# The layernorm inside a graph layer moved off TensorE, its time-step product to VectorE, and the end of a chunk's sum into the scan's PSUM bank

## What was changed

The layernorm of layer 0 is computed with the nodes on the partitions: gcn becomes four products with the activations as weights, DVE adds the bias, applies relu and takes the statistics, ACT normalises, DVE transposes 32x32 squares, and 16 small ACT copies put the squares in place. The centring of w_in by a product is gone, and so are the products "cen" and "var". DVE writes dt into its PSUM banks, ACT copies it to SBUF, and DVE, not POOL, forms dt*u from the banks. In the last unit of a chunk the product with C stays in p_h; DVE adds y to it and applies the gate, where POOL did both before. The state is not kept in the last chunk. The loads of x at the start are issued under other waits, the fill tiles between the steps of the first chunk are shared out anew, and "out" stands up to one unit earlier (after one block instead of two in the last chunk).

```diff
-FILL = {"gcn": 0, "cen": 1, "var": 3, "in_x": 7, "x_proj": 3, "dt": 18}
+FILL = {"gcn": 12, "in_x": 7, "x_proj": 3, "dt": 10}
...
 # PE
-                    pe.matmul(p_m[:, :], gcn_w, ax[:, n % 2, :], start=True, stop=True).then_inc(s_gcn, 1)
-                elif name == "cen":
-                    pe.wait_ge(s_hr, n + 1)
-                    pe.matmul(p_m[:, :], cen_w[:, :], hr[:, :], start=True, stop=True).then_inc(s_cen, 1)
-                elif name == "var":
-                    pe.wait_ge(s_sq, n + 1)
-                    pe.matmul(p_m[:, :], mean_w[:, :], sq[:, :], start=True, stop=True).then_inc(s_var, 1)
+                    for t in range(JT):
+                        last = pe.matmul(p_m4[:, t, :], ax[:, n % 2, P * t:P * (t + 1)], gcn_w, start=True, stop=True)
+                    last.then_inc(s_gcn, 1)
...
-                    pe.matmul(p_h[:, 0, :], cen_w[:, :], u[:, 0, :], start=True, stop=True).then_inc(s_wp, 1)
...
             block_part(AFTER_AT, 0, JT)
-            block_part(AFTER_AT + 1, 0, JT)
             step("out", NC - 1)
...
 # ACT
+                if name == "norm":
+                    act.wait_ge(s_hst, 2 * n + 2)
+                    act.activation(rstd[:, 2 + b, :], mv[:, 2 + b, :, 1], ACT.Ln, bias=eps_t[:, :]).then_inc(s_hrs, 1)
+                    act.wait_ge(s_hrs, 4 * n + 1)
+                    act.activation(rstd[:, 2 + b, :], rstd[:, 2 + b, :], ACT.Exp, scale=-0.5).then_inc(s_hrs, 1)
...
+                    for t in range(JT):
+                        last = act.activation(sq4[:, t, :], sq4[:, t, :], ACT.Identity,
+                                              bias=shift_h[:, t:t + 1], scale=rstd[:, 2 + b, t:t + 1])
+                    last.then_inc(s_norm, 1)
+                elif name == "moves":
+                    act.wait_ge(s_turn, n + 1)
...
+                    for q in range(P // Q if n else MOVES_0):
+                        for r in range(P // Q):
+                            last = act.activation(hr4[Q * r:Q * (r + 1), :, Q * q:Q * (q + 1)],
+                                                  turned[Q * q:Q * (q + 1), :, Q * r:Q * (r + 1)], ACT.Copy)
+                    last.then_inc(s_h, 1)
...
+                elif name == "dt_copy":
+                    for q, (g, bank) in enumerate(((1, p_two), (0, p_m))):
+                        act.wait_ge(s_dtsum, G * n + q + 1)
+                        act.activation(dt_[:, b, g, :], bank[:, :], ACT.Copy).then_inc(s_dt, 1)
...
 # DVE, last unit of a chunk
+                dve.tensor_tensor(p_h[:, :, :], p_h[:, :, :], both(spread_C[:, i % SLOTS_C, :]),
                                   ALU.mult).then_inc(s_cmul, 1)
+                dve.wait_ge(s_cmul, i + 1)
+                dve.wait_ge(s_acc, sums_of_y(i))
+                dve.tensor_tensor(p_h[:, :, :], p_h[:, :, :], y[:, b, :, :], ALU.add).then_inc(s_ysum, 1)
...
+                dve.tensor_tensor(y[:, b, :, :], p_h[:, :, :], gate[:, :, :], ALU.mult).then_inc(s_yg, 1)
...
-                if name == "var":
-                    dve.wait_ge(s_rs, n + 1)
-                    dve.tensor_tensor(hr[:, :], hr[:, :], p_m[:, :], ALU.mult).then_inc(s_h, 1)
+                if name == "stats":
+                    dve.wait_ge(s_gcn, n + 1)
+                    dve.scalar_tensor_tensor(out=p_m4, in0=gb_tiles, scalar=-1.0, in1=p_m4,
+                                             op0=ALU.mult, op1=ALU.max).then_inc(s_gb, 1)
+                    dve.wait_ge(s_gb, n + 1)
+                    dve.tensor_tensor(sq4, p_m4, gb_tiles, ALU.add).then_inc(s_relu, 1)
...
+                        last = dve.bn_stats(bn6[:, t, :], sq4[:, t, :])
...
+                        last = dve.bn_aggr(mv[:, 2 + b, t, :], bn6[:, t, :])
...
+                elif name == "turn":
+                    dve.wait_ge(s_norm, n + 1)
+                    wait(dve, s_h, n)
+                    dve.transpose(turned[:, :, :].rearrange("p t n -> p (t n)"), sq[:, :]).then_inc(s_turn, 1)
...
+                elif name == "dtu":
+                    dve.wait_ge(s_u, G * (n + 1))
+                    for q, (g, bank) in enumerate(((1, p_two), (0, p_m))):
+                        dve.wait_ge(s_dt, G * n + q + 1)
+                        dve.tensor_tensor(dtu[:, b, g, :], bank[:, :], u[:, g, :], ALU.mult).then_inc(s_dtu, 1)
...
 # POOL
-                if name == "dtu":
-                    pool.wait_ge(s_dt, G * (n + 1))
-                    pool.wait_ge(s_u, G * (n + 1))
-                    pool.tensor_tensor(dtu[:, b, :, :], dt_[:, b, :, :], u[:, :, :], ALU.mult).then_inc(s_dtu, 1)
-                elif name == "gate_y":
...
-                    pool.tensor_tensor(y[:, b, :, :], y[:, b, :, :], gate[:, :, :], ALU.mult).then_inc(s_yg, 1)
...
-                    if i:
+                    if unit:
                         add_product(i - 1)
```

More of the change, by code:

```diff
@@ L15 @@
 G = 2
+Q = 32
 S = 16
@@ L29 @@
 STAGES = 4
+MOVES_0 = 2
 WARM, WARM_W = 2, 256
@@ L163, in mlps @@
     if c < NC - 1:
-        return [(c - 1, (24, 26, 28, 30))]
-    return [(6, (6, 9, 12, 15)), (7, (24, 26, 28, 30))]
+        return [(c - 1, (25, 27, 29, 31))]
+    return [(6, (6, 9, 12, 15)), (7, (22, 24, 26, 28))]
 def chain_steps(c):
@@ L176, in chain_steps @@
     if c:
-        put(2, 0, "out", c - 1)
+        put(1, 1, "out", c - 1)
     for q, halves in mlps(c):
@@ L181, in chain_steps @@
     if c + 1 < NC:
-        at = tuple(2 * origin(c) + q - (c == 0) for q in (-1, 1, 2, 4, 9, 12))
-        for name, q in zip(("gcn", "cen", "var", "in_x", "x_proj", "dt"), at):
+        at = tuple(2 * origin(c) + q for q in (-2, 4, 9, 12))
+        for name, q in zip(("gcn", "in_x", "x_proj", "dt"), at):
             put(q // 2, q % 2, name, c + 1)
@@ L303, in two_layer_graph_kernel @@
         A = sb("A", [P, G, S])
-        mean_w = sb("mean_w", [P, P])
-        cen_w = sb("cen_w", [P, P])
+        turned = sb("turned", [P, JT, D])
+        nrstd_h = sb("nrstd_h", [P, JT])
+        nrstd = sb("nrstd", [P, JT])
+        shift_h = sb("shift_h", [P, JT])
         one_row = sb("one_row", [P, 1])
@@ L309, in two_layer_graph_kernel @@
         bm = sb("bm", [P, D])
+        gb = sb("gb", [P, D])
         scale1 = sb("scale1", [P, 1])
@@ L324, in two_layer_graph_kernel @@
         conv_b, D_skip, b1, b2 = w("conv_b"), w("D_skip"), w("b1"), w("b2")
+        sq4 = sq[:, :].rearrange("p (t n) -> p t n", t=JT)
+        hr4 = hr[:, :].rearrange("p (t n) -> p t n", t=JT)
         r4 = dbc[:, :].rearrange("p (t n) -> p t n", t=JT)
@@ L345, in two_layer_graph_kernel @@
         s_zero, s_A, s_idle = sem("s_zero"), sem("s_A"), sem("s_idle")
-        s_mean_w, s_cen_w, s_wx3, s_scales, s_one_row = (sem(n) for n in (
-            "s_mean_w", "s_cen_w", "s_wx3", "s_scales", "s_one_row"))
-        s_gw, s_bxzp, s_wp, s_win, s_bias = (sem(n) for n in ("s_gw", "s_bxzp", "s_wp", "s_win", "s_bias"))
+        s_wx3, s_scales, s_one_row = (sem(n) for n in ("s_wx3", "s_scales", "s_one_row"))
+        s_bxzp, s_win, s_bias = (sem(n) for n in ("s_bxzp", "s_win", "s_bias"))
         s_tile = [sem(f"s_tile{i}") for i in range(PIECES * JT)]
@@ L359, in two_layer_graph_kernel @@
         s_px, s_px2, s_ax, s_ax2 = (sem(n) for n in ("s_px", "s_px2", "s_ax", "s_ax2"))
-        s_gcn, s_hr, s_cen, s_sq, s_var, s_ln, s_rs, s_h = (sem(n) for n in (
-            "s_gcn", "s_hr", "s_cen", "s_sq", "s_var", "s_ln", "s_rs", "s_h"))
+        s_h0, s_gcn, s_gb, s_relu, s_hst, s_hrs, s_norm, s_turn, s_h = (sem(n) for n in (
+            "s_h0", "s_gcn", "s_gb", "s_relu", "s_hst", "s_hrs", "s_norm", "s_turn", "s_h"))
         s_xc, s_halo, s_xcopy, s_xcv, s_tap, s_conv, s_u = (sem(n) for n in (
@@ L365, in two_layer_graph_kernel @@
         s_dbcp, s_xpart, s_xsum, s_dbc = (sem(n) for n in ("s_dbcp", "s_xpart", "s_xsum", "s_dbc"))
[L366 to L370, removed]
+        s_dtp, s_abs, s_sp, s_dtsum, s_dt, s_dtu, s_yinit = (sem(n) for n in (
+            "s_dtp", "s_abs", "s_sp", "s_dtsum", "s_dt", "s_dtu", "s_yinit"))
+        s_ysum, s_yg, s_o, s_r, s_stats, s_rv, s_shift, s_x1 = (sem(n) for n in (
+            "s_ysum", "s_yg", "s_o", "s_r", "s_stats", "s_rv", "s_shift", "s_x1"))
         s_mm2, s_mr2, s_res0, s_res1, s_two_add = (sem(n) for n in ("s_mm2", "s_mr2", "s_res0", "s_res1", "s_two_add"))
@@ L425, in end_parts, with sums_of_y @@
             return [(k, slice(0, JT // 2)), (k + 1, slice(JT // 2, JT))]
+        def sums_of_y(i):
+            return (S - 1) * (i // S) + min(i % S + 1, S - 1) if i >= 0 else 0
         def layer_bank(l):
@@ L452, in _ @@
             sp_.dma_start(bm[:, :], bm_d).then_inc(s_consts_in, 16)
+            sp_.dma_start(gb[:, :], gb_d).then_inc(s_consts_in, 16)
             for k in range(NBLK):
@@ L507, in second @@
                         if unit > origin(chunk) and chunk + 1 < NC:
-                            pe.wait_ge(s_dt, G * (chunk + 1) + 1)
+                            pe.wait_ge(s_dtu, G * (chunk + 1) + 1)
```

(149 more changed lines are left out.)

34 lines of the change are left out of this document (14 added, 20 removed).

## The program it belongs to

```python
# layer 0, for 4096 nodes with 128 features
h = relu(adj @ x @ gcn_w + gcn_b)
h = (h - mean(h)) * rsqrt(var(h) + EPS) * ln_g + ln_b      # over the 128 features
xc, z = split(h @ w_in)                                    # 256 channels each
u = silu(causal_conv4(xc) + conv_b)
dbc = u @ w_xp
dt = softplus(dbc[:, :8] @ w_dt + b_dt);  B = dbc[:, 8:24];  C = dbc[:, 24:]
for each node t, in order:                                 # 16 states for each channel
    hst = exp(dt[t] * A) * hst + dt[t] * B[t] * u[t]
    y[t] = hst @ C[t]
y = (y + u * D_skip) * silu(z)
x1 = layernorm(x + y @ w_out)
# layer 1
out1 = mlp3(adj @ x1 * (2 + eps1), W1, b1);  out2 = mlp3(adj @ x2 * (2 + eps2), W2, b2)
out = layernorm(x1 + concat(out1, out2) @ Wm.T + bm)
```

## Baseline

| | |
|---|---|
| time, median of 3 runs | 820.49 us (820.03 to 822.79) |
| the profiled execution's own time | 821.7 us |
| its span in the profile | 819.9 us |
| PE busy | 805.8 us, 98% |
| POOL busy | 659.7 us, 80% |
| DVE busy | 599.7 us, 73% |
| ACT busy | 377.9 us, 46% |
| granted PE clock | 0.998 |

### Its profile

How to read it: one execution, slowest core, us unless ns; L and a number is a source line. 1 busy time by engine, 2 the same in 40 slices (tenths; PEclk the granted TensorE clock), 3 DMA queues, 4 the chain that set the end, 5 groups by cost and what they waited for, 6 DMA issues and landing times.

```text
span 819.9 us, 7302 instructions
## 1 busy us (share of the span) xinstructions
PE 805.8 (98%) x2078; PEld 365.8 (45%) x2078; DVE 599.7 (73%) x800; ACT 377.9 (46%) x615; POOL 659.7 (80%) x318
## 2 busy tenths in 40 slices
PE   8899999999999999999999999999999999999996
PEld 3344444444444444444444444444444454444453
DVE  0034898799868986898799879887988889882135
ACT  0154465357535653475347534652466445231234
POOL 2005999999999899899999999889998999970036
PEclk9999999999999999999999999999999999999999
DMA  8979767675766899899778976789867896887602
GB/s 336 385 270 368 267 242 250 231 251 201 271 202 201 333 349 355 343 352 361 245 249 320 379 278 213 254 291 384 295 235 272 327 329 245 297 306 261 254 26 78
DMA packets 63388, 227.59 MB, mean 278 GB/s; under 512 B 7394, under 2 KB 8052, under 8 KB 44916
## 3 DMA queue, kind: packets, MB, share of 16 engines
q1 hardware_dynamic: 24660, 156.33, 50.9%
q10 hardware_dynamic: 38688, 70.80, 26.4%
HBM read 224.48 MB, written 2.62 MB: 277 GB/s over the span
## 4 chain that ended last, share of the span: by engine, by line
PE 95%; DMA 4%; ACT 1%; DVE 0%; issue 0%; DVEq 0%
PE p_x L486 51%; PE p_x L509 16%; PE p_two L509 11%; DMA x_s<-x_tiles 3%; PE p_m L582 2%; PE p_dA L677 2%; PE p_m L598 2%; PE p_two L572 1%; PE p_m L565 1%; DMA ring<-adj_blocks 1%; PE p_m L602 1%; PE p_m L536 1%; PE p_m L542 1%; PE p_h L677 1%; PE p_m L594 1%; PE p_two L552 1%
## 5 line engine op out<-in xcount | busy, mean ns | idle before, releaser
L486 PE MATMUL p_x<-ring,x_s 128*128 128x512 f32 x1024 | 459.2, 597 | 4.2 <-DMA x_s<-x_tiles 4.2
L1125 POOL TENSOR_TENSOR y<-y,prod 128x1024 f32<-128x1024 f32 x127 | 299.4, 2357 | 26.6 <-DVE prod L942 25.9
L486 PEld LDWEIGHTS p_x<-ring,x_s 128*128 128x128 f32 x1024 | 193.8, 191 | 252.1 <-issue 242.5
L1116 POOL TENSOR_TENSOR bh<-spread,dtu 128x1024 f32<-128x1024 f32 x128 | 302.1, 2360 | 2.1 <-DMA spread<-bc_rows 2.0
L933 DVE TENSOR_TENSOR_SCAN p_h<-p_dA,state,bh 128x512 f32<-128x512 f32 x224 | 276.2, 1279 | 25.3 <-ACT p_dA L687 11.3
L687 ACT ACTIVATE p_dA<-dt,A 128x512 f32<-128x512 f32 x256 | 170.8, 686 | 113.0 <-DVE p_h L933 109.9
L942 DVE TENSOR_TENSOR prod<-p_h,spread_C 128x1024 f32<-128x1024 f32 x128 | 155.3, 1213 | 0.0
L509 PE MATMUL p_x<-ring,x 128*128 128x512 f32 x304 | 137.2, 593 | 0.0
L509 PE MATMUL p_two<-ring,x 128*128 128x512 f32 x208 | 94.5, 593 | 0.5 <-DVE dt L992 0.5
L509 PEld LDWEIGHTS p_x<-ring,x 128*128 128x128 f32 x304 | 57.4, 190 | 72.6 <-issue 72.6
L415 POOL TENSOR_SCALAR dtu<-prod,mv,rstd 128x128 f32<-128x128 f32 x26 | 20.3, 794 | 64.0 <-ACT rstd L920 64.0
(11 more groups left out here) (125 smaller groups left out, 579.9 us busy)
## 6 DMA issues: line engine op xcount, KB each, us to landing
ring<-adj_blocks SPq DMA_DIRECT2D x143, 1024.0 KB, 7.2
spread<-bc_rows ACTq DMA_DIRECT2D x128, 256.0 KB, 5.1
spread_C<-bc_rows ACTq DMA_DIRECT2D x128, 256.0 KB, 5.7
ring<-adj_blocks SPq DMA_DIRECT2D x8, 256.0 KB, 5.8
x_s<-x_tiles SPq DMA_DIRECT2D x8, 256.0 KB, 7.4
x_s<-x_tiles ACTq DMA_DIRECT2D x7, 256.0 KB, 7.5
out_tiles<-dtu SPq DMA_DIRECT2D x7, 256.0 KB, 2.0
pack<-pack_w ACTq DMA_DIRECT2D x1, 1026.5 KB, 11.2
```

Source lines behind the costliest of these rows:

```text
L486: return pe.matmul(bank[:, :], tiles[:, JT * m + jt, :], ring[:, i % RING, jt, :], start=opens, stop=closes)
L1116: pool.tensor_tensor(bh[:, i % 3, :, :], both(spread[:, i % SLOTS, :]), dtu[:, c % 2, :, :], ALU.mult).then_inc(s_bmul, 1)
L1125: pool.tensor_tensor(y[:, c % 2, :, :], y[:, c % 2, :, :], prod[:, i % 2, :, :], ALU.add).then_inc(s_acc, 1)
```

## Measured

New time over old: 0.9958, so close to no change.

Over 20 runs of each, the changed kernel took 817.33 us (812.91 to 820.23) and the kernel before 820.4 us (819.1 to 823.83): a ratio of 0.9958, 95% interval 0.9944 to 0.9972. It is faster by 0.4%; the forecast was 808 us, between 803.5 and 816. The profiled execution took 815.19 us, with a span of 813.4 us.

What follows compares the result with a forecast made beforehand. PE was taken to bound the kernel: 14.5 us less PE work gives 806.0 us, and 2 us allowed for PE's waits gives 808 us, between 803.5 and 816.

Steps and rivals of the forecast that it cites:

- PE's work sets the pace, and 14.5 us of it goes: Whole kernel: PE bounds it; two products a chunk (13.8 us) and one centring (0.97) go, 0.2 comes back.
- 3 were forecast: First chunk: in_x comes about 3 us later, behind twelve fill tiles.
- 2 us are enough for all waits of PE: Whole kernel: 2 us allowed in all for PE's waits, added to 806.0 us.
- The scans can just follow: DVE and POOL: about 75 us of work in a chunk of some 81, so the scans still keep up.
- the forecast 92: DVE and POOL: both stand near 92% busy after the change.
- 4.7 a chunk instead of 5.9: DVE: 5.9 us more work a chunk, from seven operations of about 0.69 us and 1.1 of statistics, less two lost.
- 6.8 a chunk, as forecast: ACT: gets about 7 us more a chunk and has room.
- Slower, at 831 us, if DVE's waits stay: If 9 of DVE's 13.7 idle us a chunk stay, a chunk takes 83.9 us, scans set the end; slower: 0.08.

## Review

### Why the forecast missed

**PE's work sets the pace, and 14.5 us of it goes: held.** Where PE didn't wait, a chunk became 1.7 us shorter, from 82.40 to 80.71 us between the "z" products of chunks 4 and 5, and with the one wait taken out of the way the kernel took 808.01 us, where the kernel before, run beside it, took 821.13 us. In that trace PE was busy for 790.3 us, 15.5 less than before, so this term was some 1.0 us too small. In the first chunk in_x came 1.5 us later (49.46 us against 47.97), where 3 were forecast, and PE didn't wait for it.

**2 us are enough for all waits of PE: this step failed.** The main cause of the small gain is one wait of PE in chunk 2. There the first block that reads x1 goes to the PSUM bank p_two, right behind the step dt; PE was idle for 5.24 us until DVE had formed dt*u, and the matmuls behind the wait, part of them at half the granted clock, took 2.05 us more. Moving the x1 blocks of chunk 2 later (the first pair by two blocks, the second by one), and nothing else, brought the changed kernel from 815.52 to 808.01 us; the same move in the kernel before changed nothing (820.76 us, ratio 0.9998, 0.9985 to 1.0011). The other waits for data of the layers' chain, 1.9 us for u, 0.6 and 0.3, stayed in that run and fit the allowance but for 0.8 us.

What the forecast overlooked follows from the change itself: dt stays in the bank until DVE forms dt*u from it, so PE's wait there went from the sum of dt to dt*u. In the trace the bank was held 3.46 us longer for it. Before, PE had come to that step 0.53 us too early, so nothing could absorb a later release, and in the changed kernel it comes another 0.86 us sooner after the step dt. With dt back in SBUF, so that PE waits for the sum alone, the wait was 2.07 us. That PE had waited almost nowhere was read as room, and it was none.

**The scans can just follow: held over the run, and it was the wrong question at the place.** DVE was busy for 587.94 of 656 us, 90%, POOL for 577.74, 88%, against the forecast 92. For POOL the forecast's own numbers give 88%, not 92: 78.3 us of a chunk less 7.1, out of 81. DVE got 37.8 us, 4.7 a chunk instead of 5.9; ACT got 54.4 us, 6.8 a chunk, as forecast. With the block moved, the scans kept up with a kernel of 808 us at the same DVE load. A share over a chunk can't tell at which step PE meets a bank that is still in use.

**Slower, at 831 us, if DVE's waits stay: did not come.** DVE's idle time from 64 to 720 us fell from 108.1 to 68.1 us, and the scans with a state stood idle for 20.4 us, where it had been 25.3. Some 8.5 us of a chunk of 82 did stay idle on DVE, near the 9 us of waits that this case counted with, but a chunk in which PE didn't wait took 80.7 us and not 83.9: the scans did not set the end.

**Open.** The changed kernel's runs spread over 7 us, and its ratio was 0.9958 in one set and 0.9923 in another; with the wait gone four runs lay within 1.1 us. That the spread is the length of this wait was not shown, and the mean granted clock doesn't explain it: it was 0.994 in the fastest and in the slowest of the twenty runs. Why DVE's unit began 0.98 us after the load of C that it follows is open too.

### What to carry to other kernels

When one engine works through a fixed order without waits, look at every step where it takes over a buffer of another chain: how early does it come, and does the change release that buffer later? A PSUM bank kept as a place of work can save a slow read (here 680 ns in place of 1721 for dt*u), and it moves the release behind everything that stands before the last reader on its engine. If such a wait shows up, try first to put other work in front of it; here the order of a few blocks was worth more than the whole measured gain.

### What the hardware showed

- A wait of 5.24 us of PE went with a granted clock at half for part of two windows (0.67, 0.65), and the matmuls behind it took 2.05 us more. A wait of 2.07 us in the run with dt in SBUF left the clock at 1.00, but one of 2.18 us in the run with the end of the sum back on POOL did not (0.83 in two windows of 5 us), and twenty matmuls behind it took 10.52 us instead of 8.85. So a wait can cost more than its length, and its length alone did not tell which one would.
- DVE's 128x512 product took 680 ns with one operand in PSUM and 1721 ns on average with both in SBUF. It is not the place of the operands alone: in the first chunk, where POOL did nothing meanwhile, the two products with both operands in SBUF took 1.28 us together; in the middle of chunk 2, with POOL at work, the same two took 3.43 us. The line of the first chunk:

```profile
66.13 1.28 DVE L1056 TENSOR_TENSOR dtu<-dt,u 128x512 f32<-128x512 f32 x2
```

  The Trainium skill, page "SBUF — State Buffer", section "Who interferes with whom", says that a DVE instruction with two SBUF inputs contends with a GpSimd instruction that reads SBUF, and that one with at most one SBUF input, outside the modes that use two ports, does not. The times agree with it: the product with one operand in PSUM took 678 to 692 ns in every chunk. So keeping dt in its bank does pay, for DVE, and costs PE at the bank.
